# Gates and spread factors on ScalarE, shared copies out of PSUM, a last stage of three tiles and three, and a new order of all units

## The chip, the cores and the metric

The kernel runs on the 8 cores of one Trainium2 chip, each with its own two sequences of the batch of 16; the cores exchange nothing. Each core has TensorE (PE in the rows; PEld is its weight load), VectorE (DVE), ScalarE (ACT), GpSimd (POOL) and SyncE (SP). The metric is the device time in microseconds of the slowest core.

## The reference, cut to what matters

Two decoder layers over x (16 x 112 x 256), each with self-attention, cross-attention to a context of 375 tokens and a feed-forward part, all before a layer norm and added to the residual. Layer 0: a one-head causal attention; a cross-attention of 16 heads in which own tokens and context tokens have softmaxes of their own, mixed by a gate g per head; a butterfly feed-forward. Layer 1: a 16-head attention with rotary positions; a cross-attention with normalised queries and keys; a gated feed-forward whose weights and activations are quantised block by block to fp4 values:

```
scale = max(max|x| over a block of 16 / 6, 1e-12)
idx   = searchsorted(MID, |x / scale|)
q     = GRID[idx] * sign(x) * scale
```

In the gated cross-attention the own part is weighted with 1/(1 + exp(g)) or 1/(1 + exp(-g)) and the context part with the other, per head, and each with the reciprocal of its softmax's sum. "Factors" below are these products.

## The kernel before, in words

A core holds two sequences (b = 0, 1) of T = 112 tokens. Nothing loops at run time: every engine has one list of units, written out by hand (`tensor`, `scalar`, `vector`, `gpsimd`, `sync`), and runs it strictly in that order; semaphores bind the lists. So the order in the five lists is the schedule.

Names: a_ is the first attention, x_ the gated cross-attention, f_ and d_ the butterfly, r_ the rotary attention, c_ the second cross-attention, m_ the fp4 feed-forward.

PSUM has eight banks. `take` gives a unit of TensorE one of two ring banks (4 and 7) in turn and waits until the engine that empties it has read its last content; `take_pair` does so for two pairs (0, 1 and 2, 3), and banks 5 and 6 sum up weighted values.

The x stage takes 8 groups of heads for each sequence. For group g of sequence b:

- `x_scores(b, g)` on TensorE fills a pair of banks (two products of 112x487);
- `x_maxima(b, g)` on VectorE (two reductions), then `x_exponentials(b, g)` on ScalarE (four exponentials with their sums, into `P` and `den`);
- `x_turn(b, g)` on TensorE: eight transposes into two ring banks, one bank for each of two heads;
- `x_turned(b, g)` on VectorE: copies both banks to `PT`;
- `x_weighted(b, u)` on TensorE, after two groups.

After group 7, VectorE's `factors("x", b)` multiplies the 32 sums with the gate (L1295), takes the reciprocal (L1302) and spreads each of them over its head's 16 columns into `wide` (L1304). TensorE's `turn_factors` transposes `wide`, ScalarE's `factors` copies the result to `wideT`, and VectorE's `scale` multiplies it onto the weighted sums. For r it is the same without a gate and half as wide.

Beside it the butterfly is folded into matrices: `fold_up(j, lot)` is four products on ScalarE (L942, `pk_up` from `f_g`) and four products with sum on VectorE (L1356), twice for j = 1 and 2; GpSimd's `fold_down(j)` does the other butterfly (L1677 to L1680). GpSimd then rounds the fp4 weights in six chunks (`m_weights(c)`), for which VectorE makes the scales of a chunk (`m_scales(c)`: a reduction of 128x704 at L1439, three small steps at L1441 to L1445, in buffers for two chunks) and `m_powers(c)`.

ScalarE's functions need a table, which `preload_act_table` loads ahead of a unit: Gelu ahead of `f_gelu(0)` and `f_gelu(1)`, Silu ahead of `m_gate(0, 0)`, and the set with logarithm and exponential behind each Gelu.

In the last stage the 704 hidden columns are taken in two halves of 352: `m_product(b, h)`, `m_gate(b, h)`, `m_hidden(b, h)` (product and quantisation on VectorE, three of four roundings on GpSimd), `m_turn_hidden(b, h)` (transposes, two tiles of 128 for the first half and four for the second), `m_turned(b, h)` on ScalarE, `m_down(b, h)`.

Of the kernel before, what the change touches and what calls it, by code (L numbers as in the profile page):

```python
# [16 lines left out]
ACT = mybir.ActivationFunctionType  # L17
# [15 lines left out]
FF = 704  # L33
FH = FF // 2
# [22 lines left out]
    "xaux": (("x_wka", KD * D), ("x_wva", KD * D), ("x_bka", KD), ("x_bva", D), ("x_g", H)),  # L57
# [62 lines left out]
def build(nc, a, out):  # L120
    with ExitStack() as ctx:
# [41 lines left out]
        x_gate = sb("x_gate", [T, 2, H])  # L163
# [61 lines left out]
        m_sc, m_rs = [sb("m_sc%d" % i, [128, 2, FF // BLK]) for i in range(2)]  # L225
# [56 lines left out]
        def tensor(pe):  # L282
# [1610 lines left out]
```

## Time and profile before

| | |
|---|---|
| time, median of 3 runs | 227.32 us (227.13 to 227.61) |
| the profiled execution, as timed | 227.95 us |
| its span on the slowest core (core 0) | 226.2 us |
| spans of the other cores | 223.0 to 225.7 us |
| TensorE busy | 183.4 us (81%) |
| VectorE busy | 149.3 us (66%) |
| ScalarE busy | 112.3 us (50%) |
| GpSimd busy | 102.1 us (45%) |

The shares are means over stages with different limits, so the profile is read by stretch: the row of a stretch gives each engine's busy time in it and the clock that TensorE was granted, as a share of 2.4 GHz (its low level is 1.2 GHz, 0.50). A row of a time line gives the start, the duration, the engine, the line of the kernel and what is written from what, and in square brackets how long the engine was idle before, and whose end it waited for.

### The profile page before, as it was taken

The numbers are of one execution on the slowest core, as the hardware profiler recorded it, in microseconds if no ns is written. First come the engines' busy times: TensorE is split into PE (matmuls) and PEld (weight loads), VectorE is DVE, ScalarE is ACT, GpSimd is POOL, SyncE is SP. The second block draws the span as 40 slices with busy tenths as digits, with TensorE's granted clock in tenths as the row PEclk, the third lists the DMA queues.
The fourth block names the chain that finished last, engine by engine and source line by source line (L and its number), as shares of the span: only waits on it lengthen the run. The fifth ranks groups of instructions, "written<-read, shape, count | busy, mean of one in ns | idle before, by whom it ended". The sixth has DMA issues, their size and how long they took to land.

```text
span 226.2 us, 3833 instructions; the slowest of 8 cores (223.0 to 226.2 us)
## 1 busy us (share of the span) xinstructions
PE 183.4 (81%) x1382; PEld 120.4 (53%) x1382; DVE 149.3 (66%) x317; ACT 112.3 (50%) x361; POOL 102.1 (45%) x72
## 2 busy tenths in 40 slices
PE   0798968799996049868999987798999999897693
PEld 0664743455654034637978654466664565454352
DVE  2223553887879999999766774567555234789970
ACT  3333218566658075353933755635736577542301
POOL 9300199999999602196763910003800610004720
PEclk9999999999999857999999999889999999999889
DMA  6999999000000000000000000000000000000000
GB/s 129 309 338 331 332 353 331 39 0 3 0 3 0 0 1 0 3 0 1 3 1 3 0 0 0 3 0 1 3 0 0 4 0 3 0 3 0 0 13 27
DMA packets 2258, 12.66 MB, mean 56 GB/s; under 512 B 256, under 2 KB 960, under 8 KB 1600
## 3 DMA queue, kind: packets, MB, share of 16 engines
q1 hardware_dynamic: 2096, 12.21, 16.7%
q8 instruction: 11, 0.18, 0.3%
q10 hardware_dynamic: 144, 0.21, 0.3%
q14 instruction: 7, 0.06, 0.1%
HBM read 12.19 MB, written 0.23 MB: 55 GB/s over the span
## 4 chain that ended last, share of the span: by engine, by line
PE 46%; DVE 21%; ACT 10%; DMA 10%; issue 6%; POOL 4%; SPq 2%; ACTq 0%; DVEq 0%; POOLq 0%
DMA pk_up<-up 10%; PE PS L569 5%; PE PS L394 4%; PE PS L657 3%; PE PS L475 3%; PE PS L465 3%; ACT P L916 3%; DVE negmax L1274 3%; PE PS L536 3%; PE PS L585 3%; PE PS L410 2%; POOL f_lowA L1651 2%; PE PS L384 2%; DVE PT L1287 2%; PE PS L431 2%
## 5 line engine op out<-in xcount | busy, mean ns | idle before, releaser
L916 ACT ACTIVATE P<-PS,negmax 112x112 f32<-112x112 f32 x64 | 28.7, 461 | 15.0 <-DVE negmax L1274 9.9
L1690 POOL TENSOR_TENSOR pk_xown<-pk_xown 128x704 f32<-128x704 f32 x6 | 10.1, 1676 | 50.6 <-DVE pk_xown L1452 50.6
L394 PE MATMUL PS<-pk_base,P 112*125 112x112 f32 x128 | 18.5, 285 | 4.8 <-issue 1.6
L394 PEld LDWEIGHTS PS<-pk_base,P 112*125 112x125 f32 x128 | 15.5, 188 | 11.9 <-issue 4.7
L1274 DVE TENSOR_REDUCE negmax<-PS 112x2 f32<-112x224 f32 (+1 forms) x32 | 19.7, 656 | 1.9 <-PE PS L384 1.9
L1287 DVE COPY PT<-PS 125x448 f32<-125x448 f32 x32 | 18.5, 614 | 2.2 <-PE PS L394 2.2
L384 PE MATMUL PS<-K,Q 64*112 64x487 f32 x64 | 18.1, 642 | 0.7 <-ACT P L916 0.6
L1688 POOL TENSOR_TENSOR pk_xown<-pk_fp,m_sc 128x704 f32<-128x704 f32 x6 | 8.4, 1399 | 14.6 <-DVE m_sc L1445 14.3
L274 POOL TENSOR_TENSOR K<-K,V 112x352 f32<-112x352 f32 x3 | 2.7, 889 | 25.8 <-DVE V L1424 25.8
L1015 ACT ACTIVATE PT<-PS 125x896 f32<-125x896 f32 x12 | 10.8, 914 | 4.9 <-PE PS L569 4.9
L916 ACT ACTIVATION_READ_ACCUMULATOR P<-PS,negmax 112x1 f32 x64 | 13.1, 204 | 0.0
L569 PE MATMUL PS<-Q,c_K 64*125 64x448 f32 x48 | 11.4, 574 | 0.0
L304 PE MATMUL PS<-pk_base,xn 112*128 112x112 f32 x20 | 4.1, 299 | 8.1 <-DMA pk_first<-first 6.8
L873 ACT ACTIVATE xnT<-PS 128x224 f32<-128x224 f32 x12 | 4.3, 357 | 12.5 <-PE PS L304 9.8
L1692 POOL TENSOR_TENSOR pk_xown<-pk_xown 128x704 f32<-128x704 f32 x6 | 10.1, 1685 | 0.5
L635 PE MATMUL PS<-pk_up,xnT 128*112 128x352 f32 x32 | 9.8, 459 | 0.0
L423 PE MATMUL PS<-pk_base,wide 112*128 112x112 f32 x12 | 2.4, 318 | 8.8 <-DVE PT L1287 8.8
L867 ACT ACTIVATE logvar<-meanvar,eps 112x1 f32<-112x1 f32 x12 | 3.5, 292 | 12.0 <-DVE meanvar L1198 12.0
L1680 POOL TENSOR_TENSOR d_w<-d_w,pk_down 128x2048 f32<-128x2048 f32 x2 | 9.0, 4514 | 0.2
L657 PE MATMUL PS<-pk_down,d_lowA 128*112 128x256 f32 (+1 forms) x24 | 7.8, 476 | 1.3 <-ACT d_lowA L1045 0.8
L1390 DVE TENSOR_REDUCE negmax<-PS 112x4 f32<-112x448 f32 x8 | 4.9, 622 | 6.1 <-PE PS L509 6.1
L977 ACT ACTIVATE pk_up<-PS,negmax 112x112 f32<-112x112 f32 x24 | 8.2, 365 | 1.5 <-DVE negmax L1390 1.5
(210 smaller groups left out, 475.4 us busy)
## 6 DMA issues: line engine op xcount, KB each, us to landing
pk_fp<-fp SPq DMA_DIRECT2D x1, 2112.0 KB, 34.4
pk_up<-up SPq DMA_DIRECT2D x1, 2084.0 KB, 21.9
pk_down<-down SPq DMA_DIRECT2D x1, 2072.0 KB, 27.5
pk_xown<-xown SPq DMA_DIRECT2D x1, 1282.0 KB, 13.1
pk_rope<-rope SPq DMA_DIRECT2D x1, 1024.0 KB, 29.0
pk_cross<-cross SPq DMA_DIRECT2D x1, 768.0 KB, 14.7
pk_ctx<-ctx SPq DMA_DIRECT2D x1, 750.0 KB, 8.0
pk_xaux<-xaux SPq DMA_DIRECT2D x1, 649.0 KB, 9.8
```

Source lines behind the costliest of these rows:

```text
L384: last = pe.matmul(PS[0:T, bank + i, 0:T + TC], Q[strip(i), b, u // 2, masked(u % 2, j), :], K[strip(i), b, u // 2, :], start=True, stop=True)
L394: last = pe.transpose(PS[0:KT, bank, t * T:(t + 1) * T], P[:, g % 2 + 2 * i, t * KT:(t + 1) * KT], ident[0:T, 0:T])
L569: last = pe.matmul(PS[0:KT, bank + i, 0:R * T], c_K[strip(i), b, m, t * KT:(t + 1) * KT], Q[strip(i), b, m].rearrange("p c t -> p (c t)"), ...
L635: last = pe.matmul(PS[0:T, bank + gu, 0:FH], xnT[:, k, tokens(b)], m_wgu[:, k, gu * FF + h * FH:gu * FF + (h + 1) * FH], start=k == 0, sto ...
L657: last = pe.matmul(PS[0:T, SUMS[b], 0:D], hqT[b][0:n, t, :], m_wdT[0:n, t, :], start=t == 0, stop=t == NTD - 1)
L916: last = act.activation(P[:, r, at:at + n], PS[0:T, bk.at(name) + i, lo:lo + n], ACT.Exp, bias=negmax[:, b, u, r, w:w + 1], accum_out=den[ ...
L1015: act.activation(PT[0:KT, at:at + 2, :], PS[0:KT, bk.at(name):bk.at(name) + 2, 0:R * T], ACT.Exp).then_inc(*bk.read(name))
L1274: last = v.tensor_reduce(negmax[:, b, u, g % 2::2, w], PS[0:T, bank:bank + 2, lo:hi], AX.X, ALU.max, negate=True)
L1287: v.tensor_copy(tiles, PS[0:KT, bk.at(name), 0:(NK + 1) * T].rearrange("p (t q) -> p t q", q=T)).then_inc(*bk.read(name))
L1680: gp.tensor_tensor(new[:], new[:], d_part, ALU.add).then_inc(s("d_folded"), 1)
L1690: gp.tensor_tensor(xr, xr, magic, ALU.add).then_inc(s("m_rounded"), 1)
L1692: gp.tensor_tensor(xr, xr, magic, ALU.subtract).then_inc(s("m_rounded"), 1)
```

## The change

1. The gate becomes a column per partition (`x_gate` is 128x2x2, `x_g` is packed as columns). `gates()` on VectorE now also takes the reciprocal, and stands behind `x_values(1)`. The product of the sums with the gate goes; ScalarE's `factors("x", b)` applies the gate as the scale of four copies of 128x112 from PSUM, where one copy of 128x448 was.
2. The spreading into `wide` goes from VectorE (a copy) to ScalarE (`spread`), for x and for r.
3. Of the two banks of each `x_turn`, VectorE copies the first and ScalarE the second.
4. The scales of the fp4 weights: `m_maxima(c)` is the reduction of one chunk, and `m_scales(lot)` the three small steps for three chunks at once; `m_sc` and `m_rs` hold all six chunks.
5. The sums of the squared queries in the c stage go into the other half of the queries' own bank.
6. The halves of the last stage are 384 and 320 columns, three tiles each.
7. The order of the units in all lists.

Of the order, two or three places are shown. ScalarE between the exponentials of the groups (1, 1) and (1, 3), before; `P` lines are exponentials, `pk_up` lines `fold_up`, `wideT` is `factors`:

```order
L916 ACTIVATE P,den<-PS,negmax 112x112
L916 ACTIVATE P,den<-PS,negmax 112x375
L942 ACTIVATE pk_up<-pk_up 128x257 x8
L942 ACTIVATE pk_up<-f_g,pk_up 128x257 x4
L916 ACTIVATE P,den<-PS,negmax 112x112
L916 ACTIVATE P,den<-PS,negmax 112x375
L916 ACTIVATE P,den<-PS,negmax 112x112
L916 ACTIVATE P,den<-PS,negmax 112x375
L942 ACTIVATE pk_up<-f_g,pk_up 128x257 x4
L873 ACTIVATE wideT<-PS 128x448
```

And now, where `PT` is the second bank of an `x_turn` and `wide` is `spread`:

```order
L933 ACTIVATE wide<-den 112x512
L917 ACTIVATE P,den<-PS,negmax 112x112
L917 ACTIVATE P,den<-PS,negmax 112x375
L917 ACTIVATE P,den<-PS,negmax 112x112
L917 ACTIVATE P,den<-PS,negmax 112x375
L874 ACTIVATE PT<-PS 125x4x112
L965 ACTIVATE pk_up<-pk_up 128x257 x8
L943 ACTIVATE wideT<-PS,x_gate 128x112 x4
L874 ACTIVATE PT<-PS 125x4x112
L965 ACTIVATE pk_up<-f_g,pk_up 128x257 x4
```

The factors moved from behind the second half of the second fold to a place ahead of it, and a copy of a bank stands between the units.

VectorE at the same place, before: `den` and `wide` are the factors, `f_g` and `pk_up` the folds, the first `m_sc` lines `m_scales(0)`:

```order
L1304 COPY wide<-den 112x512
L1356 SCALAR_TENSOR_TENSOR f_g<-pk_up 128x257 x8
L1274 TENSOR_REDUCE negmax<-PS 112x2 x2
L1287 COPY PT<-PS 125x4x112 x2
L1356 SCALAR_TENSOR_TENSOR pk_up<-f_g,pk_up 128x257 x4
L1274 TENSOR_REDUCE negmax<-PS 112x2 x2
L1356 SCALAR_TENSOR_TENSOR pk_up<-f_g,pk_up 128x257 x4
L1439 TENSOR_REDUCE m_sc<-pk_fp 128x44
L1441 TENSOR_SCALAR m_sc<-m_sc 128x44
L1443 RECIPROCAL m_sc<-m_sc 128x44
L1445 TENSOR_SCALAR m_sc<-m_sc 128x44
```

And now:

```order
L1318 TENSOR_REDUCE negmax<-PS 112x2 x2
L1329 COPY PT<-PS 125x4x112 x2
L1393 SCALAR_TENSOR_TENSOR f_g<-pk_up 128x257 x8
L1318 TENSOR_REDUCE negmax<-PS 112x2 x2
L1329 COPY PT<-PS 125x4x112
L1393 SCALAR_TENSOR_TENSOR pk_up<-f_g,pk_up 128x257 x4
L1318 TENSOR_REDUCE negmax<-PS 112x2 x2
L1393 SCALAR_TENSOR_TENSOR pk_up<-f_g,pk_up 128x257 x4
L1478 TENSOR_SCALAR m_sc<-m_sc 128x132
L1480 RECIPROCAL m_sc<-m_sc 128x132
L1482 TENSOR_SCALAR m_sc<-m_sc 128x132
```

The copy into `wide` is gone, each `x_turned` is one copy, and the three small steps are on 132 columns (the reductions of the first three chunks stand among the groups of sequence 0).

ScalarE around the second Gelu, now (`V` is `r_values(0)`, `pk_xown` the Gelu's output):

```order
L874 ACTIVATE xnT<-PS 128x2x112
L979 ACT_TABLE_LOAD
L979 ACTIVATE pk_xown<-PS,f_hb 128x112 x8
L1167 ACT_TABLE_LOAD
L1168 ACT_TABLE_LOAD
L874 ACTIVATE V<-PS 112x8x2x16
```

Before, one load stood ahead of this Gelu and one behind it; now there are two behind it. Around `m_gate(0, 0)` there is in the same way one load ahead and one more behind `m_down(1)`.

The diff, cut to its core:

```diff
-FH = FF // 2
+FH = 384
+HALVES = (0, FH), (FH, FF)
...
-        x_gate = sb("x_gate", [T, 2, H])
+        x_gate = sb("x_gate", [128, 2, KD])
...
-        m_sc, m_rs = [sb("m_sc%d" % i, [128, 2, FF // BLK]) for i in range(2)]
+        m_sc, m_rs = [sb("m_sc%d" % i, [128, NCH, FF // BLK]) for i in range(2)]
...
+            def x_turned(b, g):
+                u, name, r = g // 2, f"x_t{b}{g}1", g % 2 + 2
+                if b * NU + u >= 2:
+                    act.wait_ge(s("x_weighted"), b * NU + u - 1)
+                tiles = PT[0:KT, (u % 2) * (NK + 1):(u % 2 + 1) * (NK + 1), r * T:(r + 1) * T]
+                copy(name, tiles, PS[0:KT, bk.at(name), 0:(NK + 1) * T].rearrange("p (t q) -> p t q", q=T))
+
+            def spread(st, b):
+                act.wait_ge(s(f"{st}_rden"), b + 1)
+                d = den[:, b] if st == "x" else den[:, b, 0:1]
+                act.activation(wide[:, b, 0:d.shape[1]], bcast(d, 3, HD), ACT.Copy).then_inc(s(f"{st}_wide"), 1)
...
-                name, n = f"{st}_f{b}", (2 if st == "x" else 1) * KD * T
-                copy(name, wideT[:, b, 0:n], PS[:, bk.at(name), 0:n])
+                act.wait_ge(s("gate"), 1)
+                act.wait_ge(*bk.filled(name))
+                for i in range(2 * KD):
+                    last = act.activation(wideT[:, b, i * T:(i + 1) * T], PS[:, bk.at(name), i * T:(i + 1) * T], ACT.Copy,
+                                          scale=x_gate[:, i % 2, i // 2:i // 2 + 1])
+                last.then_inc(*bk.read(name))
...
             turned_in("r", 0)
+            f_gelu(1)
             act.preload_act_table(ACT.Gelu)
-            f_gelu(1)
             act.preload_act_table_set("natural_log_exp_and_others")
...
             m_down(0)
+            m_gate(0, 0)
+            m_down(1)
             act.preload_act_table(ACT.Silu)
-            m_gate(0, 0)
             turned_in("m", 1)
             m_gate(0, 1)
-            m_down(1)
...
-                    v.wait_ge(s("gate"), 1)
-                    v.tensor_tensor(d, d, x_gate[:], ALU.mult).then_inc(s("x_den"), 1)
-                    v.wait_ge(s("x_den"), b + 1)
...
                 v.reciprocal(d, d).then_inc(s(f"{st}_rden"), 1)
-                v.wait_ge(s(f"{st}_rden"), b + 1)
-                v.tensor_copy(wide[:, b, 0:d.shape[1]], bcast(d, 3, HD)).then_inc(s(f"{st}_wide"), 1)
...
-                v.tensor_reduce(sc, blocks(m_all[:, c * FF:(c + 1) * FF]), AX.X, ALU.max, apply_absolute_value=True).then_inc(s("m_scales"), 1)
-                v.wait_ge(s("m_scales"), 4 * c + 1)
+                v.tensor_reduce(m_sc[:, c, :], blocks(m_all[:, c * FF:(c + 1) * FF]), AX.X, ALU.max, apply_absolute_value=True).then_inc(s("m_maxima"), 1)
...
             turn_down(0)
+            m_product(0, 0)
             turn_down(1)
-            m_product(0, 0)
...
-            gp.memset(V[:], 0.0).then_inc(s("v_zeros"), 1)
-            gp.memset(P[:], 0.0).then_inc(s("p_zeros"), 1)
             gp.wait_ge(s("ld_attn"), 16)
             for b in range(NB):
                 bias("a_xb", 0, b, col["a_bo"])
+            gp.memset(V[:], 0.0).then_inc(s("v_zeros"), 1)
+            gp.memset(P[:], 0.0).then_inc(s("p_zeros"), 1)
```

## Rows read from the trace of the kernel before

**Rows 1.** Stretches: window, length; busy us of PE, PEld, DVE, ACT, POOL; clock; DMA.
```profile
70.00:80.00 10.00, 3.00 (x44) 1.96 (x44) 9.93 (x11) 3.41 (x10) 6.88 (x3) 0.85 0.00 0
80.00:90.00 10.00, 7.34 (x26) 4.26 (x26) 9.48 (x22) 7.76 (x26) 0.99 (x1) 0.64 0.00 1
...
100.00:110.00 10.00, 8.71 (x119) 7.33 (x116) 8.58 (x18) 4.76 (x19) 7.70 (x6) 1.00 0.01 2
```

**Rows 2.** VectorE's time line: `factors` twice, the fold, the r copy (start, us).
```profile
69.35 2.40 DVE L1295 TENSOR_TENSOR den<-den,x_gate 112x32 f32<-112x32 f32 x1
71.78 0.35 DVE L1302 RECIPROCAL den<-den 112x32 f32<-112x32 f32 x1
72.17 5.08 DVE L1304 COPY wide<-den 112x512 f32<-112x512 f32 x1
77.17 3.24 DVE L1356 SCALAR_TENSOR_TENSOR f_g<-pk_up 128x257 f32<-128x257 f32 x8
...
111.82 1.52 DVE L1304 COPY wide<-den 112x512 f32<-112x512 f32 x1
...
152.47 0.29 DVE L1304 COPY wide<-den 112x256 f32<-112x256 f32 x1
```

**Rows 3.** GpSimd's time line at the same place: the end of `fold_down`, `c_ones(0)`.
```profile
71.78 4.51 POOL L1680 TENSOR_TENSOR d_w<-d_w,pk_down 128x2048 f32<-128x2048 f32 x1
76.23 0.73 POOL L1701 MEMSET V<- 125x768 f32 x1
```

**Rows 4.** ScalarE's time line: the second fold's first part, and its next.
```profile
70.10 3.31 ACT L942 ACTIVATE pk_up<-pk_up 128x257 f32<-128x257 f32 x8
80.44 1.71 ACT L942 ACTIVATE pk_up<-f_g,pk_up 128x257 f32<-128x257 f32 x4 [7.04 <-DVE f_g L1356]
```

**Rows 5.** TensorE's time line: `turn_factors`, `f_expand(0)`, `f_contract(0)`.
```profile
82.14 1.01 PE L423 MATMUL PS<-pk_base,wide 112*128 112x112 f32 x4 [8.82 <-DVE PT L1287]
...
107.27 3.74 PE L465 MATMUL PS<-xnT,f_g 128*128 128x112 f32 x32
...
118.82 3.68 PE L475 MATMUL PS<-pk_down,pk_xaux 128*112 128x256 f32 x16
```

**Rows 6.** Groups by form: count, busy us, mean ns, idle before and whose end.
```profile
L1287 DVE COPY PT<-PS 125x448 f32<-125x448 f32 x32 | 18.5, 614 | 2.2 <-PE PS L394 2.2
...
L916 ACT ACTIVATE P<-PS,negmax 112x112 f32<-112x112 f32 x32 | 11.2, 351 | 15.0 <-DVE negmax L1274 9.9 <-PE PS L394 5.1
...
L873 ACT ACTIVATE wideT<-PS 128x448 f32<-128x448 f32 x2 | 1.1, 536 | 0.8 <-PE PS L423 0.8
```

**Rows 7.** VectorE's time line: `m_scales(1)`, the start of `m_scales(2)`, and what follows it.
```profile
96.37 0.87 DVE L1439 TENSOR_REDUCE m_sc<-pk_fp 128x44 f32<-128x704 f32 x1
97.28 1.57 DVE L1441 TENSOR_SCALAR m_sc<-m_sc 128x44 f32<-128x44 f32 x1
...
99.35 0.97 DVE L1445 TENSOR_SCALAR m_sc<-m_sc 128x44 f32<-128x44 f32 x1
...
100.90 0.87 DVE L1439 TENSOR_REDUCE m_sc<-pk_fp 128x44 f32<-128x704 f32 x1
...
102.58 0.52 DVE L1450 TENSOR_SCALAR pk_xown<-pk_xown 128x704 int32<-128x704 int32 x1
```

**Rows 8.** ScalarE's time line: a table load, what follows it, and two idle times.
```profile
131.10 1.28 ACT L1128 ACT_TABLE_LOAD   x1
132.40 0.38 ACT L873 ACTIVATE V<-PS 112x256 f32<-112x256 f32 x1
135.44 0.36 ACT L873 ACTIVATE K<-PS 128x224 f32<-128x224 f32 x1 [2.66 <-PE PS L495]
...
204.03 0.36 ACT L873 ACTIVATE xnT<-PS 128x224 f32<-128x224 f32 x1 [2.27 <-PE PS L623]
```

**Rows 9.** TensorE's time line: the last `m_turn_hidden` and the last `m_down`.
```profile
219.94 0.55 PE L645 MATMUL PS<-pk_base,V 112*128 112x112 f32 x4
...
221.26 2.13 PE L657 MATMUL PS<-pk_down,d_lowA 128*112 128x256 f32 x8 [0.77 <-ACT d_lowA L1045]
```

More of the change, by code:

```diff
@@ L556, in c_query_squares @@
             def c_query_squares(b):
-                bank = take(f"c_qs{b}")
-                pe.wait_ge(s("c_qsq"), b + 1)
-                pe.matmul(PS[:, bank, 0:KD * T], headsum, c_sq[:, b, :], start=True, stop=True).then_inc(*bk.full(f"c_qs{b}"))
+                pe.wait_ge(s("c_qsq%d" % b), 1)
+                pe.matmul(PS[:, bk.at(f"c_q{b}"), KD * T:2 * KD * T], headsum, c_sq[:, b, :], start=True, stop=True).then_inc(s("c_qsum%d" % b), 1)
             def c_scores(b, m, t):
@@ L716, in tensor @@
             x_turn(0, 6)
+            x_turn(0, 7)
+            x_scores(1, 1)
             x_weighted(0, 2)
-            x_scores(1, 1)
-            x_turn(0, 7)
             x_scores(1, 2)
             x_turn(1, 0)
+            x_turn(1, 1)
+            x_weighted(0, 3)
+            turn_factors("x", 0)
             x_scores(1, 3)
-            x_turn(1, 1)
             x_turn(1, 2)
-            x_weighted(0, 3)
             x_scores(1, 4)
-            turn_factors("x", 0)
             fold_down(0)
@@ L784, in tensor @@
             r_scores(1, 0, 0)
+            turn_factors("r", 0)
             r_scores(1, 0, 1)
-            turn_factors("r", 0)
             r_weighted(0, 2)
@@ L1049, in gate_exponentials @@
                 for i, sign in enumerate((1.0, -1.0)):
-                    last = act.activation(x_gate[:, i, :], col["x_g"][0:T, :], ACT.Exp, scale=sign)
+                    last = act.activation(x_gate[:, i, :], col["x_g"], ACT.Exp, scale=sign)
                 last.then_inc(s("gate_exp"), 1)
@@ L1111, in scalar @@
             turned_in("f", 0)
+            x_turned(1, 4)
             x_exponentials(1, 6)
+            x_turned(1, 5)
             x_exponentials(1, 7)
+            x_turned(1, 6)
+            spread("x", 1)
             act.preload_act_table(ACT.Gelu)
@@ L1140, in scalar @@
             r_keys(1)
+            spread("r", 0)
             factors("r", 0)
@@ L1147, in scalar @@
             c_key_norms(1, 0)
+            spread("r", 1)
             deviation(4, 0)
@@ L1251, in gates @@
                 v.wait_ge(s("gate_exp"), 1)
-                v.tensor_scalar(x_gate[:], x_gate[:], 1.0, 1e30, ALU.add, ALU.min).then_inc(s("gate"), 1)
+                v.tensor_scalar(x_gate[:], x_gate[:], 1.0, 1e30, ALU.add, ALU.min).then_inc(s("gate_sum"), 1)
+                v.wait_ge(s("gate_sum"), 1)
+                v.reciprocal(x_gate[:], x_gate[:]).then_inc(s("gate"), 1)
             def x_queries(b):
@@ L1499, in vector @@
             norm(1, 1)
-            gates()
             v.wait_ge(s("ld_xown"), 16)
@@ L1505, in vector @@
             x_values(1)
+            gates()
             x_maxima(0, 0)
@@ L1605, in vector @@
             context_values("c", 0, 2)
-            factors("r", 1)
             r_scores_turned(1, 2)
@@ L1848 @@
     spread("x_bva", bias[2 * D:])
-    spread("x_g", g["L0_xattn_g"])
+    column("x_g", np.repeat(g["L0_xattn_g"], HD))
     rows("x_wo", g["L0_xattn_Wo"])
```

147 lines of the change are left out of this document (84 added, 63 removed).

## The prediction, before the result was known

> **What bounds the kernel now.** I read the stretches first, then the engines' own time lines, then the groups by form. In the stretch from 70 to 80 us TensorE is busy 3.00 us of 10 while VectorE is busy 9.93, from 80 to 90 VectorE is at 9.48, and from 100 to 110 at 8.58 beside a TensorE that is back at 8.71 [rows 1]. So VectorE bounds the kernel from about 69 to 107 us and TensorE leads behind that; what the change is worth is decided in the first.
>
> The hole itself: VectorE's `factors("x", 0)` takes three instructions, a product of 112x32 that lasts 2.40 us, a reciprocal of 0.35 us and a copy of 112x512 that lasts 5.08 us [rows 2]. The same copy lasts 1.52 us the second time, and its half-size form 0.29 us [rows 2], so its own work is well under a microsecond. The rest is waiting: the product ends where GpSimd begins its next instruction, at 71.78; the copy runs on to 77.2, while GpSimd's 4.51 us product and the memset behind it end at 76.3 and 77.0 [rows 3]. I read that as two engines that can't both be at SBUF with these forms. TensorE waits 8.82 us for the copy before it can turn the factors [rows 5], and then runs at a granted clock of 0.64 of full speed over the 80 to 90 stretch, the low level of 1.2 GHz for most of it, after that idle time [rows 1].
>
> TensorE is not the only one that waits. ScalarE has done the first half of the butterfly's second fold by 73.4 (70.10 plus 3.31 us) and sits 7.04 us until VectorE, behind its long copy, delivers `f_g` [rows 4]. All that follows in this stage, exponentials, copies out of PSUM, the layer norm, hangs on that chain. So the 8.82 us are not the gain: which engine is late next decides.
>
> **The change part by part.** The sum is made against the profiled execution (span 226.2 us, 227.95 us as timed, 0.3% above the median of 227.32); a saving there is taken off the median unchanged.
>
> *1. The stall.* The product with the gate goes (the gate, now a scale of ScalarE's copy out of PSUM), the copy goes to ScalarE (`spread`), VectorE keeps a reciprocal of 0.35 us, which showed no wait between GpSimd's instructions [rows 2]. VectorE also gives every second bank of `x_turn` to ScalarE, 0.61 us each [rows 6], and so reaches the second fold before ScalarE has its input ready. The bound then is ScalarE: it starts the fold at 70.10 plus a delay L, hands over the first four tiles after half of 3.31 us, VectorE needs 3.24 us for its eight [rows 2, 4], and one copy of a bank (nearest row: 128x448 out of PSUM, 0.54 us [rows 6]) stands ahead of the next fold. That is 70.10 + 1.66 + 3.24 + 0.54 + L = 75.5 + L, against 80.44 now [rows 4]: a gain of 4.9 - L.
>
> L is what ScalarE's new work costs before that point: eleven bank copies, at 0.54 us 5.9 us, and the spreading of 112x512, 0.6 by the same row scaled to its width, together 6.5 us at most. It is not all late: ScalarE waits 15.0 us over its 32 exponentials of the stage [rows 6], and a copy that falls there is free. Nor is it zero: TensorE's ring has two banks, every second `x_turn` now needs one that ScalarE empties in its queue order, behind a unit of exponentials. I followed units from hand to hand with these durations: ScalarE is even up to the third unit, about 1 us late at the fifth, 2.4 at the seventh, and 1.9 at the fold, where the order had some slack. Ends 0 and 6.5, taken 1.9: **minus 3.0 us**. GpSimd's own fold ends at 76.3 in either kernel, nothing of it moved [rows 3]; TensorE reaches the first `fold_down` at about 78, so that is cover, by under 2 us.
>
> *2. VectorE between 80 and 107 us.* There it loses three bank copies of 0.61 us, and the scales of the fp4 weights are made in two lots: `m_scales(1)` lasts from 96.37 to 100.3, 3.9 us, since its small tensor_scalars of 1.57 and 0.97 us also stand against GpSimd [rows 7]; now it is the reduction alone, 0.87 us. `m_scales(2)` took from 100.90 to the next instruction at 102.58 [rows 7], and loses 0.8 us. The first lot's steps on 132 columns take what one chunk's four steps took. Relief: 1.8 + 3.0 + 0.8 = 5.6 us, less a reciprocal of 0.35: 5.2. It counts in full if VectorE stays the bound and not at all if ScalarE, which gets three more copies here, is. I take half, since VectorE, at 9.48 and 8.58 of 10, and ScalarE, at 7.76 and 4.76, come close to each other with it [rows 1]: **minus 2.5 us** (0 to minus 5.2). So `f_expand(0)` would start near 107.27 - 5.5, at 101.8 [rows 5].
>
> *3. From there to `f_contract(0)`,* at 118.82 now [rows 5], TensorE is the bound. ScalarE's factors become four pieces with a scale instead of one copy of 0.54, and one bank copy is added; one of TensorE's banks waits for them. Ends 0 and 1.1 us, taken **plus 0.3**.
>
> *4. The two table loads.* The explicit loads now stand behind `f_gelu(1)` and `m_gate(0, 0)`, so an automatic one stands ahead of each and the explicit one is an extra: two loads of 1.28 us. The next function starts 0.02 us after a load [rows 8]. The first falls where ScalarE idles 2.66 us before it copies the keys, the second where it idles 2.27 us before the last token tile [rows 8]. Taken **zero**, 2.6 if both covers are gone. The Trainium skill, "ScalarE: Activation LUTs", What ACT_TABLE_LOAD costs, speaks against this: a switch of sets also drains for about 1.38 us, 2.66 us in all. The rows show 1.28 and a start at once. By the page the first extra load would outlast its cover a little, and the sum would be some 0.6 us worse, an estimate from that page that stays within the forecast's own band.
>
> *5. The r stage and c stage.* VectorE's copy of 112x256, 0.29 us, becomes a ScalarE one of some 0.4 with one more hand-over; `turn_factors("r", 0)` comes one unit earlier. Both within 0.5 us either way, on a stretch in which TensorE has other work: zero. The skill's "Perfetto Trace Analysis", Optimizing Scalar/DVE Operations, says such a copy is faster on VectorE where that has a performance mode, and is to be moved only when VectorE is full. The 0.29 us row bears that out for r, inside the half microsecond above; for x the 5.08 us row stands against it.
>
> *6. The start.* GpSimd adds the bias before its two memsets, `gates()` moves behind `x_values(1)`; TensorE's chain there waits for a weight load and GpSimd's low factors, which are untouched: zero.
>
> *7. The end.* Splits of 384 and 320 columns make three tiles and three. Behind the last `m_turn_hidden` stand three transposes instead of four (0.55 us for four) and six products instead of eight (2.13 us) [rows 9]: 0.14 + 0.53, and `m_down(1, 0)` grows by as much ahead of it, into TensorE's idle time. **Minus 0.7** (0 to minus 1.5).
>
> Sum: -3.0 - 2.5 + 0.3 - 0.7 = -5.9 us: 227.32 - 5.9 = **221.4 us** (222.0 for an execution like the profiled).
>
> **The rivals.** *Bigger gain.* L is nil and VectorE's relief counts in full: -4.9 - 5.2 + 0.3 - 0.7 = -10.5, 216.8 us. For it: ScalarE's 15.0 us of waits; against: the ring of two banks.
>
> *Smaller gain.* Part 2 gives nothing, as ScalarE's queue is full from 70 to 107: -3.4, 223.9 us. The loads not hidden, where the change doesn't do what its words say, gives 224.0.
>
> *Slower: ScalarE's queue takes VectorE's place.* Each bank copy stands behind a unit of exponentials, so TensorE stalls at every second `x_turn` in the stretch from 42 to 77 us. With all of L, 6.5 us, part 1 is +1.6, part 2 zero, part 3 at its 1.1, part 7 as above: +2.0, 229.3 us. It decides from L = 5.3 on, half a microsecond for each of the eleven copies. For it: ring of two, queues in order; against: idle time enough in every unit.
>
> *The clock.* With TensorE fed, the low stretch at 80 to 90 may go; there it costs TensorE at most 7.34 x (1 - 0.64) = 2.6 us [rows 1]. I put no gain on it, as the chain ran through VectorE and ScalarE then.
>
> **How the numbers follow.** Forecast (218.5 to 223) 0.48; bigger gain 0.20; smaller gain 0.18; within 0.2%, which is about what a measurement of this kernel can tell, 0.04; slower 0.10. So faster 0.86, same 0.04, slower 0.10. The range of 216.5 to 226 us takes in the bigger gain and the smaller one with its loads, and leaves out the slower end and the tails.
>
> **What would show it.** No gap of 8.8 us before the transposes of `turn_factors("x", 0)`, VectorE's `fold_up(1, 0)` at about 74 instead of 77.2, and the granted clock between 75 and 90 above 0.64: part 1. ScalarE's `fold_up(2, 0)` starting near 77.5 (75.5: L was nil; 82: the slower rival). `f_expand(0)` near 102, `f_contract(0)` near 113.6: parts 2 and 3. TensorE's waits for ScalarE's `PT` copies, near zero before as VectorE had all of them, at a few microseconds in total: L. Two more table loads of 1.28 us with no one waiting behind them: part 4. Last product to end of span shorter by 0.7: part 7. The forecast is wrong if ScalarE's load goes over 9 of 10 before 70 us, or if another 7 us wait stands in VectorE's queue against GpSimd, at `gates()` or in the lots of scales.

## The result, and the profile after

Over four runs of each, the changed kernel took 224.51 us (223.93 to 225.81) and the kernel before 227.22: a ratio of 0.9868, 95% interval 0.9829 to 0.9907, or 2.7 us faster. Measured again (e5 below), the ratio was 0.9898 (0.9872 to 0.9923), 2.3 us. The forecast was 221.4, 5.9 us faster, with a band of 218.5 to 223. The time lies outside that band and inside the range, nearest to the rival of a smaller gain (223.9).

Spans and clocks of three cores, after:

```profile
core 0: 220.4 us, clock 0.960
core 1: 222.3 us, clock 0.958
...
core 5: 219.5 us, clock 0.967
```

and before:

```profile
core 0: 226.2 us, clock 0.962
core 1: 223.2 us, clock 0.977
...
core 5: 225.7 us, clock 0.955
```

Before, cores 0 and 5 were some 2.5 us behind the six others (223.0 to 223.7), and all rows ahead of the prediction are those of core 0. After, another core is the slowest, and the mean granted clock is lower on seven of eight cores. So cores have to be compared stretch by stretch. The hole on core 1 of the kernel before, on the time lines of all engines:

```profile
33.66 1.07 PE L384 MATMUL PS<-K,Q 64*112 64x487 f32 x4
...
70.31 4.53 POOL L1680 TENSOR_TENSOR d_w<-d_w,pk_down 128x2048 f32<-128x2048 f32 x1
...
70.90 4.00 DVE L1295 TENSOR_TENSOR den<-den,x_gate 112x32 f32<-112x32 f32 x1
...
71.65 3.31 ACT L942 ACTIVATE pk_up<-pk_up 128x257 f32<-128x257 f32 x8
...
75.73 3.24 DVE L1356 SCALAR_TENSOR_TENSOR f_g<-pk_up 128x257 f32<-128x257 f32 x8
...
79.00 1.71 ACT L942 ACTIVATE pk_up<-f_g,pk_up 128x257 f32<-128x257 f32 x4 [4.05 <-DVE f_g L1356]
...
80.70 1.01 PE L423 MATMUL PS<-pk_base,wide 112*128 112x112 f32 x4 [5.83 <-DVE PT L1287]
...
105.82 3.74 PE L465 MATMUL PS<-xnT,f_g 128*128 128x112 f32 x32
```

The hole lasts 5.83 us here, against 8.82 on core 0 [rows 5]: the product with the gate ends at 74.90, when GpSimd's product ends at 74.84, and the copy behind it is short (0.49 us). On core 0 the copy was held as well, beside GpSimd's product and memset up to 77.0 [rows 2, 3]. The same place after, on core 5, whose clock was full up to 79 us:

```profile
32.61 1.07 PE L385 MATMUL PS<-K,Q 64*112 64x487 f32 x4
...
70.00 4.53 POOL L1720 TENSOR_TENSOR d_w<-d_w,pk_down 128x2048 f32<-128x2048 f32 x1
...
72.57 3.34 ACT L965 ACTIVATE pk_up<-pk_up 128x257 f32<-128x257 f32 x8
...
72.59 0.60 PE L424 MATMUL PS<-pk_base,wide 112*128 112x112 f32 x4
...
74.35 3.27 DVE L1393 SCALAR_TENSOR_TENSOR f_g<-pk_up 128x257 f32<-128x257 f32 x8 [2.37 <-ACT pk_up L965]
...
75.77 1.12 ACT L943 ACTIVATE wideT<-PS,x_gate 128x112 f32<-128x112 f32 x4
...
76.95 0.69 PE L395 MATMUL PS<-pk_base,P 112*125 112x112 f32 x4 [2.13 <-ACT wideT L943]
...
78.17 1.70 ACT L965 ACTIVATE pk_up<-f_g,pk_up 128x257 f32<-128x257 f32 x4
...
102.15 3.74 PE L466 MATMUL PS<-xnT,f_g 128*128 128x112 f32 x32
```

The transposes of `turn_factors` no longer wait [rows 5], the gap of TensorE behind them is 2.13 us, and VectorE now waits for ScalarE ahead of the fold, not ScalarE for VectorE [rows 4]. The wait in [rows 5] had not ended with the copy into `wide`, which the prediction names, but with a bank copy: the row says `PT`. On core 0 the copy into `wide` ended at 77.25 [rows 2], and VectorE came to the two banks of `x_turn(1, 2)` behind the fold:

```profile
81.48 1.13 DVE L1287 COPY PT<-PS 125x448 f32<-125x448 f32 x2
```

The transposes began at 82.14, when the first of them was empty. Where the copy into `wide` is gone but the order stays (e4 below, core 1), they still wait:

```profile
81.33 1.01 PE L423 MATMUL PS<-pk_base,wide 112*128 112x112 f32 x4 [7.73 <-DVE PT L1304]
```

With GpSimd out of the way too (e7) it is 4.05 us. The new order has `x_turn(1, 2)` behind `turn_factors`, so the bank that they take is empty when they come. But ScalarE begins `fold_up(1,0)` 39.96 us after the first `x_scores`; on core 1 before it was 37.99.

Granted clock by stretch (columns as in [rows 1]), after, core 1 and then core 5:

```profile
40.00:50.00 10.00, 8.47 (x31) 4.34 (x28) 5.40 (x10) 6.19 (x26) 9.92 (x4) 0.67 0.08 33
...
90.00:100.00 10.00, 9.33 (x41) 5.87 (x42) 8.44 (x18) 4.96 (x15) 5.78 (x4) 0.83 0.01 2
...
40.00:50.00 10.00, 6.83 (x38) 4.36 (x40) 8.08 (x14) 7.48 (x29) 9.92 (x4) 1.00 0.03 11
...
80.00:90.00 10.00, 9.00 (x32) 5.16 (x30) 9.22 (x21) 7.24 (x26) 1.38 (x1) 0.71 0.00 0
...
90.00:100.00 10.00, 9.19 (x79) 5.89 (x78) 7.44 (x16) 5.52 (x19) 7.54 (x5) 1.00 0.01 2
```

Core 1 runs 6.8 us at 1.2 GHz from 43.5 us on, where no core of the kernel before did; cores 2 and 3 do the same, cores 0 and 6 have 3.4 us of it between 43 and 53. Core 5 has its first low stretch at 79. Below, a core is "caught" at a place where its granted clock falls to 1.2 GHz.

The table gives the starts on the time lines of each core, subtracted in turn; "low" marks those in which the clock was at 1.2 GHz for a part.

| from, to | before, core 0 | before, core 1 | after, core 5 | after, core 1 |
|---|---|---|---|---|
| `x_scores(0,0)` to `fold_up(1,0)` | 39.76 | 37.99 | 39.96 | 41.85 low |
| to `fold_up(2,0)` | 10.34 low | 7.35 low | 5.60 | 5.59 |
| to `f_expand(0)` | 26.83 low | 26.82 low | 23.98 low | 25.28 low twice |
| to `f_contract(0)` | 11.55 | 11.55 | 11.83 | 11.83 |
| to the first `c_scores` | 54.10 low | 52.66 | 53.53 low | 51.94 |
| to `m_turn(0)` | 22.45 | 22.45 | 22.22 | 22.19 |
| to the last product's end | 28.02 low | 28.03 low | 27.07 low | 27.14 low |

### The profile page after: what moved, and what is told of

It reads as the page before. It is cut to its first block, busy times and chain, and to the rows that moved or that the text cites. A ratio compares the mean times of both kernels' runs of the same rounds, so it can differ in the third digit from the quotient of the medians.

```text
span 222.3 us, 3826 instructions; the slowest of 8 cores (219.5 to 222.3 us)
## 1 busy us (share of the span) xinstructions
PE 188.8 (85%) x1382; PEld 122.5 (55%) x1382; DVE 129.1 (58%) x284; ACT 124.5 (56%) x389; POOL 102.0 (46%) x72
## 4 chain that ended last, share of the span: by engine, by line
PE 67%; ACT 13%; DVE 11%; issue 4%; DMA 2%; POOL 1%; SPq 0%; ACTq 0%; DVEq 0%
PE PS L395 6%; PE PS L318 5%; PE PS L385 5%; PE PS L569 5%; PE PS L476 3%; ACT P L917 3%; PE PS L466 3%; PE PS L311 3%; ACT pk_up L965 3%; PE PS L411 3%; PE PS L658 3%; PE PS L585 3%; PE PS L537 3%; DMA pk_first<-first 2%; PE PS L636 2%
## 5 line engine op out<-in xcount | busy, mean ns | idle before, releaser
L395 PE MATMUL PS<-pk_base,P 112*125 112x112 f32 x128 | 19.6, 295 | 8.2 <-ACT wideT L943 2.1
L395 PEld LDWEIGHTS PS<-pk_base,P 112*125 112x125 f32 x128 | 16.2, 197 | 15.6 <-issue 3.8
L385 PE MATMUL PS<-K,Q 64*112 64x487 f32 x64 | 19.6, 692 | 1.8 <-ACT P L917 1.7
L874 ACT ACTIVATE PT<-PS 125x448 f32<-125x448 f32 (+1 forms) x18 | 9.4, 521 | 11.5 <-PE PS L395 10.1
L275 POOL TENSOR_TENSOR K<-K,V 112x384 f32<-112x384 f32 (+1 forms) x3 | 2.7, 908 | 26.4 <-DVE V L1461 26.4
L917 ACT ACTIVATION_READ_ACCUMULATOR P<-PS,negmax 112x1 f32 x64 | 13.8, 216 | 0.0
L1329 DVE COPY PT<-PS 125x448 f32<-125x448 f32 x16 | 9.9, 616 | 5.1 <-PE PS L395 5.1
L636 PE MATMUL PS<-pk_up,xnT 128*112 128x384 f32 (+1 forms) x32 | 11.9, 523 | 0.4 <-ACT xnT L874 0.4
L1732 POOL TENSOR_TENSOR pk_xown<-pk_xown 128x704 f32<-128x704 f32 x6 | 10.1, 1676 | 0.5
L1246 DVE TENSOR_SCALAR xn<-X,meanvar,rstd 112x256 f32<-112x256 f32 x12 | 6.1, 510 | 5.5 <-ACT rstd L870 5.5
L1734 POOL TENSOR_TENSOR pk_fp<-pk_xown,m_sc 128x704 f32<-128x704 f32 x6 | 8.4, 1407 | 0.5
```

What stands on the lines that cost most here:

```text
L385: last = pe.matmul(PS[0:T, bank + i, 0:T + TC], Q[strip(i), b, u // 2, masked(u % 2, j), :], K[strip(i), b, u // 2, :], start=True, stop=True)
L395: last = pe.transpose(PS[0:KT, bank, t * T:(t + 1) * T], P[:, g % 2 + 2 * i, t * KT:(t + 1) * KT], ident[0:T, 0:T])
L636: last = pe.matmul(PS[0:T, bank + gu, 0:hi - lo], xnT[:, k, tokens(b)], m_wgu[:, k, gu * FF + lo:gu * FF + hi], start=k == 0, stop=k == KD ...
L874: act.activation(dst, src, ACT.Copy).then_inc(*bk.read(name))
L917: last = act.activation(P[:, r, at:at + n], PS[0:T, bk.at(name) + i, lo:lo + n], ACT.Exp, bias=negmax[:, b, u, r, w:w + 1], accum_out=den[ ...
L1329: v.tensor_copy(tiles, PS[0:KT, bk.at(name), 0:(NK + 1) * T].rearrange("p (t q) -> p t q", q=T)).then_inc(*bk.read(name))
```

## The experiments

All rows of the experiments are of the changed kernel or the kernel before with one edit; ratios are to the kernel before, run on the same chip.

**e1, the bank copies back to VectorE.** `x_turned` on ScalarE and its 16 calls go, VectorE's copies both banks:

```diff
-            x_turned(0, 0)
...
-                u, name, r = g // 2, f"x_t{b}{g}0", g % 2
+                for i in range(2):
+                    name, r = f"x_t{b}{g}{i}", g % 2 + 2 * i
```

> The changed kernel with every bank of x_turn copied by VectorE again; gates, spreading and factors stay on ScalarE. ScalarE loses 16 copies of about 0.54 us, VectorE gets 16 more of 0.61. Theory 1 (ScalarE's queue took VectorE's place and gave the gain back): ScalarE's fold_up(1,0), which starts at 72.4 to 75.7 us on the eight cores of the changed kernel, starts 1 us or more earlier, and the time falls from 224.5 to about 222.5. Theory 2 (the prediction's part 2, VectorE is the bound again from 80 to 107 us when it carries the copies): fold_up(1,0) moves by less than that, VectorE's busy share of 80 to 100 us goes back over 9 of 10, f_expand(0) comes 1 to 3 us later, and the time rises to 225.5 to 227. If both hold in part they cancel: 224 to 225.

0.9911 (0.9881 to 0.9941), not to be told from the changed kernel. On cores 1, 4 and 7, with a full clock there, `fold_up(1,0)` comes 38.9 us after `x_scores(0,0)` instead of 39.95, as theory 1 has it. But from there to `fold_up(2,0)` it takes 6.14 to 6.97 us instead of 5.60, so on two of the three the second comes no earlier: VectorE's fold now starts beside GpSimd's product. On core 7:

```profile
L1370 DVE SCALAR_TENSOR_TENSOR f_g<-pk_up x8: 470/471/2421, 73.9 to 78.6; 128x257 f32<-128x257 f32 x8
```

```profile
71.45 4.54 POOL L1697 TENSOR_TENSOR d_w<-d_w,pk_down 128x2048 f32<-128x2048 f32 x1
```

(The first gives the count; the shortest, median and longest in ns; and the first and last start.) One product of eight lasts 2.42 us instead of 0.47. `f_expand(0)` comes 26.0 after `fold_up(2,0)` instead of 24.0, with 3.4 us of low clock at 89 or 90, which costs 0.9 to 1.3 us in other runs (e11, the changed kernel). That leaves some 0.7 to 1.1 us for theory 2, an estimate.

**e2, two places of the start as before.**

```diff
-            x_scores(0, 2)
             fold_up(3)
+            x_scores(0, 2)
...
-            fold_up_first(1)
             x_exponentials(0, 1)
+            fold_up_first(1)
```

> The changed kernel with the order of two places at the start of the cross stage as before: fold_up(3) ahead of x_scores(0,2) on TensorE, x_exponentials(0,1) ahead of fold_up_first(1) on ScalarE. In the changed kernel four of eight cores have the low TensorE clock from about 43.5 us on, for 3.4 or 6.8 us, which no core had before. Theory 1 (the new order of the start brings the low clock there): no core has it here, f_expand(0) comes at 102 to 103 us on every core, and the time falls by 2 to 3 us, to about 222. Theory 2 (where the clock falls is a matter of the core's phase, not of these two places): some cores still have a low stretch between 43 and 53 us, and the time stays at 224 to 225.

0.9908 (0.9877 to 0.9939). Seven cores have no low clock ahead of 76.8 us; core 7 has it at 42 for 3.4 and at 52 for 6.8, and is the slowest, at 225.0. The windows of core 7 and of core 1:

```profile
50.00:60.00 10.00, 9.54 (x40) 5.23 (x44) 4.26 (x8) 5.90 (x21) 9.84 (x5) 0.66 0.01 2
...
50.00:60.00 10.00, 8.12 (x70) 4.54 (x66) 6.45 (x11) 7.66 (x30) 9.84 (x5) 1.00 0.01 2
```

Its `fold_up(1,0)` comes 44.05 us after `x_scores(0,0)`, that of core 1 39.89: in one execution, 10.2 us of low clock cost 4.2. In the two traces of the changed kernel five and eight cores are caught there, here one; but the time does not fall, as three others are caught at 88 us, seven at 135 to 143 and four at 213 to 215. For the time these two places matter little.

**e3, the table loads ahead again.**

```diff
-            f_gelu(1)
             act.preload_act_table(ACT.Gelu)
+            f_gelu(1)
...
+            act.preload_act_table(ACT.Silu)
             m_gate(0, 0)
             m_down(1)
-            act.preload_act_table(ACT.Silu)
```

> The changed kernel with the two table loads ahead of f_gelu(1) and m_gate(0,0) again, so the two automatic extra loads of 1.28 us go. Prediction (part 4, the extra loads lie under idle time): within 0.3 us of 224.5, and the functions behind start where they did. Rival (they stand on the path): up to 2.6 us faster, 222. By the Trainium skill, "ScalarE: Activation LUTs", What ACT_TABLE_LOAD costs, the switch also drains, and the estimate from that page is 0.6 us faster, 223.9.

0.9907 (0.9869 to 0.9944), and at the same place of the low clock the two stretches in which the loads stand are those of the changed kernel to 0.07 us. The extra loads on ScalarE's time line, after:

```profile
128.58 2.07 ACT L979 ACTIVATE pk_xown<-PS,f_hb 128x112 f32<-128x112 f32 x8
130.66 1.28 ACT L1167 ACT_TABLE_LOAD   x1
131.95 1.28 ACT L1168 ACT_TABLE_LOAD   x1
133.25 0.38 ACT L874 ACTIVATE V<-PS 112x256 f32<-112x256 f32 x1
135.00 0.36 ACT L874 ACTIVATE K<-PS 128x224 f32<-128x224 f32 x1 [1.37 <-PE PS L496]
```

The idle time ahead of the keys' copy shrank from 2.66 [rows 8] to 1.37 us, by one load; ahead of the last token tile it is 0.45 us, against 1.76 in e3. Nobody waits.

**e4, the factors alone, on the kernel before.** Gates as a scale of ScalarE's copies, and

```diff
             x_exponentials(1, 2)
+            spread("x", 0)
             fold_up(1, 0)
```

> The kernel before with part 1's first half alone: the gates become a scale of ScalarE's copies of the x factors, ScalarE spreads the x factors ahead of fold_up(1,0); every bank of x_turn stays on VectorE and all orders stay. Theory 1 (the stall is the gain): VectorE's second fold starts at about 74 instead of 75.6 to 77.2 us, ScalarE's fold_up(2,0) at 75.9 to 77.5 instead of 78.9 to 80.4, the long low clock of 10.2 us on two cores shrinks to 6.8 or goes, and the time is 223.5 to 225 against 227.2. Theory 2 (VectorE's backlog from 80 to 107 us takes it back): fold_up(2,0) comes earlier, f_expand(0) stays at 105.7 to 107, the time is 226.5 to 227.5. Theory 3 (another of VectorE's instructions waits against GpSimd instead): an instruction of several us stands between 69 and 78 us, 227.

0.9956 (0.9936 to 0.9976). Theory 3: the stall moved. VectorE's instructions of the second fold on core 1, and GpSimd's time line there:

```profile
L1372 DVE SCALAR_TENSOR_TENSOR f_g<-pk_up x8: 473/474/4177, 72.6 to 79.1; 128x257 f32<-128x257 f32 x8
```

```profile
72.03 4.51 POOL L1696 TENSOR_TENSOR d_w<-d_w,pk_down 128x2048 f32<-128x2048 f32 x1
76.48 0.73 POOL L1717 MEMSET V<- 125x768 f32 x1
```

One of eight lasts 4.18 us instead of 0.47: the fold begins at 72.64, and GpSimd's product, begun at 72.03, ends at 76.54. Each of the eight has two inputs in SBUF, which the row names together as `pk_up`. The Trainium skill, "SBUF — State Buffer", Who interferes with whom, has the rule: a VectorE instruction with two inputs in SBUF contends with a GpSimd instruction that reads SBUF, and the order of issue decides which of two blocks. The rows agree. From `fold_up(1,0)` to `fold_up(2,0)` e4 takes 5.1 to 9.0 us, depending on where the core stands against GpSimd.

**e7, GpSimd's last sum shortened in e4:** the kernel leaves out seven of its eight tiles.

```diff
-                gp.tensor_tensor(new[:], new[:], d_part, ALU.add)
+                last = slice(0, 1) if j == HIGH - 1 else slice(0, NHT)
+                gp.tensor_tensor(new[:, last], new[:, last], d_part[:, last], ALU.add)
```

> The kernel of e4 with GpSimd's last sum of the down matrix, 4.51 us, done for one of its eight tiles only (seven are left out). In e4 one instruction of VectorE's second fold lasted up to 4.18 us instead of 0.47, until GpSimd's sum and memset had ended. Theory 1 (GpSimd's end is the floor under this place, whichever of VectorE's instructions stands there): all eight instructions of the fold last about 0.47 us, fold_up(2,0) starts 4.9 to 5.1 us after fold_up(1,0) on every core, against 5.1 to 9.1 in e4, so at 74.5 to 78. Theory 2 (VectorE's backlog from there on takes it back): fold_up(2,0) comes earlier, f_expand(0) 26.8 us behind it as before. Rival (something else stretches VectorE's fold): it still has an instruction over 1 us.

On core 1, VectorE's fold and GpSimd:

```profile
L1372 DVE SCALAR_TENSOR_TENSOR f_g<-pk_up x8: 480/482/487, 74.2 to 77.0; 128x257 f32<-128x257 f32 x8
```

```profile
69.97 0.72 POOL L1697 TENSOR_TENSOR d_w<-d_w,pk_down 128x256 f32<-128x256 f32 x1
```

One run took 225.7 us. `fold_up(2,0)` comes 5.04 to 5.05 us after `fold_up(1,0)` on every core, and `f_expand(0)` 26.82 to 26.86 behind that, as before. Theory 1: GpSimd's end is the floor of this place, whichever VectorE instruction stands there. What is won here is kept; VectorE's backlog behind it is a cost of its own.

**e5, the changed kernel again.**

> The changed kernel unchanged, beside the others of this call. Its ratio to the kernel before was 0.987; if the low clock falls on other cores in each execution, its runs spread by 1 us and more again and the low stretches of the profiled run lie at 43 to 50 us on some cores and not on others. On cores without one before 79 us, x_scores(0,0) to ScalarE's fold_up(1,0) is 39.9 to 40.0 us and fold_up(2,0) to f_expand(0) 24.0, as before.

0.9898 (0.9872 to 0.9923). All eight cores now have a low stretch at 41 to 50 us, three of them 3.4 and five 6.8 us long, so the 39.95 could not be read here (41.06 to 42.29). `fold_up(2,0)` to `f_expand(0)` is 23.97 on the five cores with nothing but the usual low stretch at 79 to 82 in it.

**e6, the last stage as before** (on the changed kernel).

```diff
-FH = 384
+FH = 352
...
-            m_product(0, 0)
             turn_down(1)
+            m_product(0, 0)
```

> The changed kernel with the last stage as before: halves of 352 columns (two tiles and four), the products and table load in the old order. Prediction (part 7): 0.7 us slower, 0 to 1.5; from the two traces, where the start of m_turn(0) to the last product shrank from 28.0 to 27.1 us: 0.9 slower. Rival (the low clock at 206 or 214 us makes the difference, not the split): no difference between cores with the same low stretch.

0.9900 (0.9881 to 0.9919): no difference that can be measured. From `m_turn(0)` to the last product's end it takes 27.6 us without a low stretch and 28.5 with one of 3.4, the changed kernel 27.07 in e9 without one and 28.5 to 28.7 with one at 213 us. The split with its order is worth half a microsecond at full clock; where a core is caught, nothing.

**e8, e11 and e9, TensorE kept busy in its waits.** Products whose result no one reads, into free columns of a bank, ahead of units that wait:

```diff
+            def hold(n):
+                for _ in range(n):
+                    pe.matmul(PS[:, SUMS[1], 448:512], ident, ident[:, 0:64], start=True, stop=True, skip_group_check=True)
...
+            hold(10)
             x_turn(0, 0)
```

> The changed kernel with 66 matmuls of 64 columns, whose result no one reads, where TensorE waits: ahead of x_turn(0,0) 10, x_turn(0,2) 8, x_scores(0,7) 7, the second bank of x_turn(1,2) 14, fold_down(0) 5, m_turn(1) 8, m_turn_hidden(0,0) 14. At about 0.14 us each, as a transpose of 112x112 takes, they lie inside waits of 0.8 to 2.1 us. Theory 1 (the low clock follows TensorE's idling, and costs the change part of its gain): fewer low stretches, none at 43 to 50 us, the one of 6.8 us at 79 us shorter or gone, and 1 to 4 us less than the changed kernel. Rival (the clock falls for another reason, or the fillers are in the way): the same low stretches as in the changed kernel, and 0 to 1 us more.

> The changed kernel with the first three groups of e9's fillers alone (6, 5 and 4, ahead of x_turn(0,0), x_turn(0,2) and x_scores(1,0)). If the low stretch at 41 to 53 us, which five to seven of eight cores had, is what separates the cores at fold_up(1,0) (39.9 us behind x_scores(0,0) without it, 41.2 with 3.4 us of it, 41.9 with 6.8): none has it, all cores are at 39.9 to 40.2, and the time falls by 1 to 1.5 us to about 224. Rival (the core then falls to the low clock later instead): 225, with more or longer low stretches behind 70 us.

> The changed kernel with fillers fitted to the waits. In e8 one filler took 0.23 us, not 0.14, so its groups outlasted their waits by up to 1.1 us, and seven stood ahead of x_scores(0,7), where TensorE does not wait. Now: 6 ahead of x_turn(0,0), 5 x_turn(0,2), 4 x_scores(1,0), 2 x_turn(0,7), 3 x_turn(1,1), 8 second bank of x_turn(1,2), 3 fold_down(0), 6 x_turn(1,3), 5 m_turn(1), 8 m_turn_hidden(0,0): each shorter than its wait of 0.6 to 2.1 us. Theory 1 (the low clock after TensorE's idling takes back part of the change's gain): x_scores(0,0) to fold_up(1,0) at 39.9 to 40.2 us on every core, as on the undisturbed cores of the changed kernel, fewer low stretches, and 1.5 to 4 us less than its 225. Rival (filling costs what the clock gives): 224.5 to 226.

e8: 0.9966 (0.9944 to 0.9988). The low stretches at 43 and 79 us went, one at 86 to 92 came on every core, and the fillers outlasted the waits: 41.8 us to `fold_up(1,0)`. e11: 0.9890 (0.9868 to 0.9912); 39.9 us on six cores, 40.7 on one, 43.9 on the one that was still caught, at 49 us. The time is that of the changed kernel, as the rival had it: cores are caught later, from 77 us on. e9: 0.9895 (0.9869 to 0.9921); the mean clock rose from 0.96 to 0.98, 39.9 us on six cores, and the stretch from 77 to 87 us runs at full clock on seven, where `fold_up(2,0)` to `f_expand(0)` still takes 23.97 on cores with no low clock in it. So that low stretch had cost nothing. In exchange all eight cores were caught at 134 to 143 us (four in the changed kernel), and four again at 213 (not five, as e12's expectation has it).

**e10, the hole of the kernel before filled.**

```diff
+            hold(25)
             turn_factors("x", 0)
```

> The kernel before with 25 fillers (5.8 us) in TensorE's hole ahead of turn_factors(x,0), which lasts 5.8 us on core 1 and 8.8 on core 0. The low stretch of 6.8 to 10.2 us behind the hole goes or is shorter. Prediction (no gain on the clock there, as the chain runs through VectorE and ScalarE): fold_up(2,0) to f_expand(0) stays at 26.8 us and the time within 0.3 us of 227.5. Rival (the low clock costs there): up to 2.6 us faster.

1.0069 (1.0046 to 1.0092), slower, which neither theory had. The windows of core 1 with the hole filled:

```profile
76.00:88.00 12.00, 9.49 (x65) 7.35 (x64) 11.70 (x28) 7.76 (x26) 0.06 (x1) 1.00 0.01 2
88.00:100.00 12.00, 10.04 (x37) 6.50 (x36) 8.91 (x18) 4.29 (x14) 4.17 (x3) 0.72 0.00 0
```

and of core 1 before:

```profile
76.00:88.00 12.00, 6.00 (x21) 3.60 (x22) 11.70 (x28) 7.76 (x26) 0.43 (x1) 0.72 0.00 1
88.00:100.00 12.00, 9.33 (x50) 5.67 (x54) 11.39 (x21) 5.04 (x15) 6.71 (x5) 1.00 0.01 1
```

The low stretch moved from 77 to 88 us, where TensorE leads: `f_expand(0)` came 29.46 us after `fold_up(2,0)` instead of 26.82. On cores 2 and 7, without a low clock between 86 and 108 us, it stayed at 26.84 and 26.82.

**e12, fillers up to the end,** on e9, with those at 130 to 140 us in the other free bank:

```diff
+            hold(4, 0)
             r_scores(0, 0, 0)
...
+            hold(5, 0)
             c_keys(0, 1)
...
-            hold(8)
+            hold(10)
             m_turn_hidden(0, 0)
             m_product(1, 1)
+            hold(3)
             m_turn_hidden(0, 1)
```

> The kernel of e9 with more fillers: 4 ahead of r_scores(0,0,0) and 5 ahead of c_keys(0,1), where TensorE waits 1.1 and 1.3 us, 10 instead of 8 ahead of m_turn_hidden(0,0), and 3 ahead of m_turn_hidden(0,1). In e9 every core had 3.4 us of low clock at 134 to 143 us (53.5 us from f_contract(0) to the first c_scores against 51.95 without), and five had another at 213 us (28.5 us from m_turn(0) to the last product against 27.1). Theory 1 (the low clock follows TensorE's waits at those places and costs 1.55 us at each): both go, f_contract(0) to c_scores is 51.95 and the end 27.1 us on every core, and the time is 1.5 to 3 us under e9's 225, so under both kernels. Rival (the low clock comes back elsewhere, as it moved from 77 to 87 us in e10): 224.5 to 226, with a low stretch at another place that costs as much.

0.9790 (0.9766 to 0.9814), 223.04 us: faster than both kernels. On core 7:

```profile
130.00:140.00 10.00, 9.23 (x71) 6.50 (x70) 5.33 (x12) 6.07 (x32) 0.00 (x0) 1.00 0.00 0
140.00:150.00 10.00, 9.65 (x96) 6.90 (x97) 8.09 (x16) 6.03 (x28) 0.29 (x1) 1.00 0.01 2
```

`f_contract(0)` to the first `c_scores` takes 51.9 to 52.0 us on every core, and four cores (1, 2, 6 and 7) have a full clock to their last product; they took 217.4 to 218.7 us. Core 0 was caught at 81 us for 13.7 and took 222.2, cores 4 and 5 at 88 for 3.4, core 3 at the end (29.2 instead of 27.1 us). Theory 1, at the places that it names and on most cores.

## Why the prediction was right in direction and twice too large

*Part 1, predicted minus 3.0: the step that failed.* Its L was right: ScalarE begins the fold 39.96 - 37.99 = 1.97 us later (taken: 1.9), half of it the bank copies (e1: 1.07) and about half a microsecond the spreading (e4 and e7: 38.51 on cores with a full clock). (The ends given for L count eleven bank copies ahead of the fold; ten stand there, and the eleventh is the one that the sum prices apart.) The copies do fall into ScalarE's idle time, as two groups show:

```profile
L917 ACT ACTIVATE P<-PS,negmax 112x112 f32<-112x112 f32 x32 | 11.5, 360 | 3.7 <-DVE negmax L1318 3.7
...
L874 ACT ACTIVATE PT<-PS 125x448 f32<-125x448 f32 x16 | 8.9, 555 | 10.1 <-PE PS L395 10.1
```

15.0 us of waits ahead of the exponentials [rows 6] became 3.7 there and 10.1 ahead of the copies. The hand-over of the fold was right too: 5.60 us against the 5.44 of the sum (1.66 + 3.24 + 0.54). What was mis-sized is the 4.9 that stood against L. It was read on core 0, the slowest. `fold_up(1,0)` to `fold_up(2,0)` lasted 10.34 and 11.36 us on cores 0 and 6, and 7.03 to 8.10 on the six others; on core 1 the same sum gives 7.35 - 5.44 = 1.9, and L takes all of it. Per core of the usual kind part 1 is 1.97 - 1.75, plus 0.2. And the step "VectorE reaches the second fold before ScalarE has its input ready, the bound then is ScalarE" left out GpSimd: the fold has two inputs in SBUF as the gate's product has, and is held in its place when it comes early (e4). ScalarE's delay of 2 us carried it to GpSimd's end on seven cores, which was luck; on core 4 its first product still lasted 1.52 us. A smaller L is not worth its full size: in e1 it was 1.07 us smaller, and `fold_up(2,0)` came between 0.5 us earlier and 0.3 later than on core 5. And that TensorE "waits 8.82 us for the copy" was misread: it waited for a bank behind VectorE's fold, and by the rows the order removed that wait (the order was not tried alone).

*Part 2, predicted minus 2.5:* 26.82 to 23.98, minus 2.84 at the same place of the low clock. The size is right, a little more than half of the relief, but half was a guess between its ends. Only a part was tried alone: the bank copies carry some 0.7 to 1.1 us by e1, the factors nothing (e4 and e7 keep 26.8); the scales of the weights and the order were not separated. *Part 3, plus 0.3:* plus 0.28. *Part 4, zero:* zero (e3); the 0.6 us worked out from the Trainium skill, "ScalarE: Activation LUTs", What ACT_TABLE_LOAD costs, did not appear. (With the covers of 2.66 and 2.27 us the page's 2.66 would give 0.4, an estimate, and not 0.6.)

*Part 5, zero:* missed by 1.0. 52.66 became 51.94 and 22.45 became 22.19. On TensorE's time line the lead first appears behind `turn_factors("r", 0)`, one unit earlier now; that it is the cause was not tried alone. *Part 6, zero:* the start of the x stage differs by 3.4 to 3.8 us between cores of one execution in both kernels, more than anything that could be read. *Part 7, minus 0.7:* minus 0.9 by the two traces on core 1; at full clock minus 0.2 (core 6 before took 27.23 us without a low stretch) to minus 0.5 (e6); nothing in the time.

The sum for a core of the usual kind is then +0.2 - 2.84 + 0.28 - 1.0 - 0.9 = -4.2 us, and about -3.6 at full clock in either kernel. The times show 2.7 and 2.3.

*The clock, predicted zero:* right for the stretch that the prediction looked at (e9, and the other way round in e10: what costs there is a low stretch that comes later), wrong in leaving out a loss elsewhere. After, cores are caught at 43 to 50 us, where 6.8 us of low clock cost 41.85 - 39.96 = 1.9 us; at 91, where 3.4 cost 25.28 - 23.98 = 1.3; and at 134 to 146, where 3.4 cost 1.6. The slowest of eight cores sets the time, so it is enough that one is caught. That the missing 1 to 2 us are this is borne out by e12, though not proved by it: with the low stretches mostly gone the changed kernel gains 4.7 us, but over a kernel before that kept its own. Taking away those at 43 to 50 us alone, on seven cores (e11), gave nothing.

Of the rivals, the smaller gain named the size but not the cause (part 2 was not zero). "ScalarE's queue takes VectorE's place" did not decide: L stayed far under 5.3. The sign came from part 2 and the small ones.

## What to carry to other kernels

Read a stall on all cores before pricing its removal: the slowest core may owe its place to where it stood against another engine, and the others set the time once it is mended. When VectorE stands against GpSimd, ask which of its next instructions would be held there too: here products with two inputs in SBUF were, and the one-input copy into `wide` (5.08 us on core 0, 0.49 on core 1), while copies out of PSUM took their usual 0.61 us beside GpSimd's product (e1). Moving one away hands the wait to the next; only GpSimd's end, or a later start, removes it. Read also whose end a wait names: TensorE's hole outlasted the copy that was moved (7.73 us in e4). A saving of a few microseconds on TensorE can be lost to the granted clock somewhere else, so compare stretch by stretch, and look at where a low stretch falls: in a stretch that another engine bounds it costs nothing.

## What the runs showed that was not expected

- Low clock for 3.4 us costs between nothing and 1.6 us by its place: nothing at 77 to 87 us, 0.9 to 1.3 at 88 to 94, 1.6 at 134 to 146, nothing at 205 to 209 and 1.5 at 213 to 217. A core that falls at 212 to 214 and stays low to its end loses 2.1 to 2.7 (core 4 of the changed kernel: 29.6 us from `m_turn(0)` on instead of 27.1).
- In one execution cores with the same instructions are caught at different places, or not at all: 39.8 to 44.0 us over the same stretch in e2.
- Filling one wait of 5.8 us moved the low stretch by 11 us and made the kernel slower (e10); filling thirteen waits of 0.6 to 2.1 us took most of them away and made it faster (e12). Why a single filled hole only moves it stays open.
